# Moving the transposes of P ahead of the projections in a fused attention and MLP layer

### What is the reference?

```python
def attn(x, Wqkv, Wout, bout, ...):          # x: (8, 2048, 1024), 16 heads of 64, 8 chunks of 256 tokens
    q, k, v = split(x @ Wqkv.T)
    scores = einsum('bhnqd,bhnkd->bhnqk', qc, kc) * dh ** -0.5    # inside each chunk
    scores = scores * lam[None, :, :, None, :]   # lam: by head and position, a small MLP of log(pos)
    out = softmax(scores) @ vc
    return out @ Wout.T + bout
def ffn(x, Wr, W1, b1, W2, b2):              # only expert 7 of 8 is computed
    probs = softmax(x @ Wr.T)
    return (gelu(x @ W1[7] + b1[7]) @ W2[7] + b2[7]) * probs[:, 7:8]
x = layernorm(x + attn(x))
x = layernorm(x + ffn(x))
```

### What does the change do?

The call of `p_transpose` moves up, from behind the first projection group of the half step to in front of it. The order of the users of each PSUM bank stays as it was, and so do the programs of the other engines.

```diff
@@ -649,6 +649,8 @@
             u = i - 4
             if 0 <= u < NU:
                 score_unit(u)
+            if 0 <= u - 2 < NU:
+                p_transpose(u - 2)
             if not odd and g < NP:
                 q_unit(g)
             if odd:
@@ -656,8 +658,6 @@
                     v_unit(0)
                 if g + 1 < NP:
                     v_unit(g + 1)
-            if 0 <= u - 2 < NU:
-                p_transpose(u - 2)
             if not odd:
                 if g == 0:
                     w_transpose(1)
```

### What does the profiler show before the change?

The page is one execution under the profiler, slowest core; times in us unless marked ns, Lnnn a source line. Parts: engine busy times, 40 slices in busy tenths (PEclk is TensorE's granted clock), DMA queues, the critical chain, the costliest instruction groups (busy, mean ns, idle before and its releaser), DMA issues.

```text
span 871.1 us, 14293 instructions; the slowest of 8 cores (863.1 to 871.1 us)
## 1 busy us (share of the span) xinstructions
PE 796.3 (91%) x4586; PEld 382.4 (44%) x4672; DVE 372.3 (43%) x681; ACT 306.7 (35%) x835; POOL 216.4 (25%) x389
## 2 busy tenths in 40 slices
PE   4771898999999899968999999999999999999996
PEld 2440444444444344434444444444444444444443
DVE  1231565667777577675651443003440034500233
ACT  4130455555555555544223112331113311133210
POOL 5211555666655456565100000000000000000000
PEclk9795999999999999988999999999999999999999
DMA  9998989999999799899739012000220002200021
GB/s 117 102 145 136 151 122 131 130 132 122 133 129 141 126 134 134 161 246 217 243 130 330 28 70 96 1 1 25 73 79 18 1 1 97 72 25 1 1 97 49
DMA packets 35560, 90.36 MB, mean 104 GB/s; under 512 B 4792, under 2 KB 4952, under 8 KB 33952
## 3 DMA queue, kind: packets, MB, share of 16 engines
q1 hardware_dynamic: 19184, 59.99, 29.2%
q0 software_dynamic: 16128, 29.37, 25.9%
q10 hardware_dynamic: 176, 0.07, 0.0%
HBM read 100.82 MB, written 33.69 MB: 154 GB/s over the span
## 4 chain that ended last, share of the span: by engine, by line
PE 73%; DMA 17%; issue 3%; DVE 3%; ACT 1%; POOL 1%; SPq 1%; DVEq 0%; ACTq 0%; POOLq 0%
PE b_ps L423 28%; PE sc_ps L423 27%; PE av_ps L423 8%; DMA z1d<-xring 7%; PE tr_ps L423 6%; DMA xnat<-x 5%; DMA wnat<-wqkv 3%; PE tr_ps L563 2%; DMA xring<-x 2%; DVE nm L864 1%; PE tr_ps L440 1%; ACT pex L816 1%; SPq L328 1%; PE b_ps L440 1%; POOL wnat L351 1%
## 5 line engine op out<-in xcount | busy, mean ns | idle before, releaser
L423 PE MATMUL sc_ps<-x1T,w1r 128*128 128x512 bf16 x751 | 167.2, 379 | 1.0 <-issue 0.2
L816 ACT ACTIVATE pex<-sc_ps,nm 128x256 bf16<-128x256 f32 x256 | 119.8, 479 | 134.9 <-DVE nm L864 110.6
L394 POOL TENSOR_SCALAR pex<-pex,rr 128x256 bf16<-128x256 bf16 x256 | 118.0, 474 | 149.8 <-DVE rr L898 149.5
L811 ACT ACTIVATE hT<-sc_ps,b1col 128x512 bf16<-128x512 f32 x128 | 87.8, 687 | 174.8 <-PE sc_ps L423 174.8
L423 PE MATMUL b_ps<-xT,wqkvT 128*128 128x512 bf16 x489 | 120.7, 389 | 4.8 <-issue 2.3
L423 PEld LDWEIGHTS sc_ps<-x1T,w1r 128*128 128x128 bf16 x768 | 74.8, 98 | 89.5 <-issue 0.5
L423 PE MATMUL b_ps<-w2sb,hT 128*128 128x512 bf16 x502 | 111.3, 379 | 0.5
L1029 DVE SCALAR_TENSOR_TENSOR xres<-bbc,p,xres 128x1024 f32<-128x1024 f32 x16 | 20.5, 1280 | 155.1 <-ACT xres L845 155.1
L864 DVE TENSOR_REDUCE nm<-sc_ps 128x4 f32<-128x1024 f32 x64 | 77.2, 1206 | 0.3 <-issue 0.3
L423 PEld LDWEIGHTS b_ps<-w2sb,hT 128*128 128x128 bf16 x512 | 50.2, 98 | 60.3
L423 PEld LDWEIGHTS b_ps<-xT,wqkvT 128*128 128x128 bf16 x512 | 47.0, 99 | 57.3 <-issue 13.4
(11 more groups left out here) (103 smaller groups left out, 696.1 us busy)
## 6 DMA issues: line engine op xcount, KB each, us to landing
w1img<-w POOLq DMA_DIRECT2D x32, 256.0 KB, 25.1
w2img<-w POOLq DMA_DIRECT2D x32, 256.0 KB, 14.3
w2sb<-w2img SPq DMA_DIRECT2D x8, 1024.0 KB, 14.7
xres<-z1d SPq DMA_DIRECT2D x16, 512.0 KB, 3.4
out<-xres SPq DMA_DIRECT2D x32, 256.0 KB, 2.2
lams<-lamd SPq DMA_DIRECT2D x56, 128.0 KB, 13.8
xring<-x SPq DMA_DIRECT2D x14, 512.0 KB, 14.7
z1d<-xring SPq DMA_DIRECT2D x14, 512.0 KB, 16.3
```

The source lines that it names most:

```text
L394: k = e.tensor_scalar(q, q, rr[:, (u % 2) * 4 + j:(u % 2) * 4 + j + 1], 1.0, ALU.mult, ALU.mult)
L423: return e.matmul(out, lhsT, rhs, start=start, stop=stop, skip_group_check=True)
L811: e.activation(hT[:, f * 512:f * 512 + 512], sc_ps[:, (n % 4) * 512:(n % 4) * 512 + 512], AF.Gelu, bias=b1col[:, f:f + 1], scale=1.0).then ...
L816: return e.activation(pex[:, (u % 4) * 1024 + j * 256:(u % 4) * 1024 + j * 256 + 256], sc_ps[:, (u % 2) * 1024 + j * 256:(u % 2) * 1024 + ...
```

### How fast was the old version?

| what | value |
|---|---|
| time, median of 3 runs (lowest to highest) | 871.84 us (871.72 to 872.78) |
| the profiled execution, its own time | 872.65 us |
| its span on the slowest core | 871.1 us |
| TensorE matmul busy | 796.3 us, 91% |
| VectorE busy | 372.3 us, 43% |
| ScalarE busy | 306.7 us, 35% |
| GpSimd busy | 216.4 us, 25% |
| chain that ended last: TensorE, DMA | 73%, 17% of the span |
| TensorE busy from 210 to 250 us (attention) | 39.42 of 40 us |
| TensorE busy from 90 to 130 us (attention, early) | 35.38 of 40 us |

### Did it help?

The kernel now needs 3.0% more time.

The changed kernel took 897.5 us (median of 4 runs, 895.28 to 899.04) against 871.78 us for the kernel before (median of 4 runs): a ratio of 1.0295, with a 95% interval of 1.0268 to 1.0322. It is slower by 25.7 us.

What follows compares the result with a forecast made beforehand. TensorE was taken to bound the middle of attention. New stalls of 30 us, less 5.7 on P·V, less up to 4 on GpSimd's scaling, gave about +19 us: 890 us, range 878 to 899.

Steps and rivals of the forecast that it cites:

- the new stalls: TensorE in attention: P's moved-up transposes would wait for copies of x and x1 out of their shared PSUM bank, 30 us.
- two savings: TensorE in attention: 5.7 us less waiting at P·V, and up to 4 us less waiting for GpSimd's scaling.
- VectorE's order as part of the stall: VectorE copies the shared bank out only after its reciprocals, for x tiles also after statistics; x1 wait about 1.2 us.
- The size of the stalls: P's transposes behind x1 and x tiles: 11 us for x1, 13 and 6 us for x, 30 us in sum.
- Nine x1 tiles: P's transposes behind nine x1 tiles would wait about 1.2 us each with the handover, 11 us in all.
- the step from which the forecast read its 1.2 us: An x1 step before the change: scores began at 344.86 and took 0.39, the tile's copy ended at 346.23.
- Twelve x tiles: P's transposes behind x tiles: seven would wait 1.8 us each, 13 us, and five early ones 1.2 us, 6 us.
- The step that failed: Seven early odd steps with only a weight transpose between P's transposes and P·V: P·V's waits, 5.7 us, would go.
- The other saving: TensorE's one wait for GpSimd's scaling, 3.8 us, would shrink when TensorE comes later, saving up to 4 us.
- The rival: VectorE, freed of waiting for P's transposes, empties the bank in time; only 5.7 us remain, 866 us; faster given 0.06.

### Why was the prediction right, and which of its terms were not?

The forecast was slower, 890 us with a range of 878 to 899; measured were 897.5 us against 871.8. The direction and the mechanism held. That the range held, with 1.5 us to spare, is partly luck, because errors in the sum cancelled: the new stalls were put about 7 us too high (30 forecast, 23 measured), two savings about 8 us too high (5.7 and up to 4 forecast, 1.3 measured), and about 6 us came on top for which the forecast had no term. Its terms add up to 20 us; it says 19, and 890 us is 18 above the time before.

**The main cause is a PSUM bank that the transposes of P share with those of x and x1.** A tile of x or x1 is transposed into it at the end of a half step, and VectorE copies it out late in its own order. Before, a projection group of 1.9 us stood between; moved up, P's transposes have only the scores, 0.39 us, to cover the copy. On the slowest core they waited 15.2 us for x and 8.8 us for x1, and TensorE, the engine that bounds this stage, never gets it back. Moving the transposes up only behind such tiles (22 of 57 steps) took 898.5 us, the full loss; moving them up everywhere else took 873.4 us; the kernel before took 870.3 beside both. The Trainium skill (Perfetto Trace Analysis, Optimization Strategy) says that one gap which keeps returning on the engine that should be full can mean that PSUM lacks room for the next tile; this trace agrees, with a gap of 0.5 to 2.1 us behind each of the 21 tiles that share the bank with P. No run here gave P a bank of its own.

- **VectorE's order as part of the stall: right.** The forecast said that the copy comes late because it stands behind reciprocals and statistics. With the copies put ahead of these, the kernel took 886.3 us beside 870.3 for the kernel before: the loss fell from 25.7 to 16.0 us. By the profiles, 7.6 us of the difference stand in the steps behind a tile and 1.7 in the lower clock of half step 38, which goes with it; another 1.5 is in half steps 17 and 18, which the edit does not touch. The other part of each stall, about 0.8 us a tile, is what the copy (0.69 us) and its handovers (0.1 and 0.26 us) leave beyond the scores' 0.39 us. The copy there starts 0.1 us behind the tile's transposes, so an earlier place on VectorE has little left to win.
- **The size of the stalls: 30 us forecast, 23 measured.** Nine x1 tiles at 1.2 us were put at 11 us; the steps grew by 0.78 to 1.07 us, 8.8 us in all. In the step from which the forecast read its 1.2 us, the copy started 0.68 us after the scores; moved, it started 0.45 us after them. Twelve x tiles were put at 19 us; the steps behind eleven of them grew by 14.4 us, four by 0.99 and seven by 1.34 to 1.65 (half step 38 without its lower clock). The twelfth stands right behind the wait for the load of x: P's transposes wait 0.51 us there, and the length of that step varies by more than this from core to core.
- **The step that failed: 5.7 us saved on P·V.** In the early odd half steps, which transpose weights on both sides of P·V, P·V waited for the copy of P, and that wait did go. But right behind P·V stands a second weight transpose, which needs the copy of the first one. Both waits ran at the same time, and only the later end counts. The timeline of the changed kernel on core 0 shows it in step 15:

```profile
137.79 0.61 PE L440 MATMUL b_ps<-identbf,wnat 128*128 128x128 bf16 x8
138.33 0.41 PE L423 MATMUL av_ps<-pts,vtok 128*64 128x256 bf16 x4
139.61 0.61 PE L440 MATMUL b_ps<-identbf,wnat 128*128 128x128 bf16 x8 [0.87 <-DVE woT L946]
```

  P·V starts at once, and the weight transpose behind it waits 0.87 us. Over eight such steps on the slowest core these waits are 5.8 us: the wait moved one unit down. Six of the steps gained 0.22 us each, 1.3 us in place of 5.7.
- **The other saving, up to 4 us on the wait for GpSimd's scaling, did not show in the time.** Before, one core of eight had this wait, 3.8 us in half step 48, where GpSimd itself had stood 7.79 us for a load of x; with the clock at half behind it that step took 10.78 us there and 5.22 on the other seven cores. After the change no core has it. But the time is that of the slowest core, and that core stood above the median core by 3.5 us before (median of 12 runs) and by 4.1 after (median of 4).
- **Not foreseen: TensorE at half clock, and a pause.** Half step 38 took 8.2 us on five of eight cores and 6.53 on three: on the five the granted clock fell to 0.50 right after the wait, on the three it stayed at 1.00. In half step 42 the same happened on three cores, 8.46 us against 6.78. And steps 17 and 18 grew by 4.3 us: a pause inside a run of transposes, with the clock at half behind it. With the 4.3 us and the 1.7 of half step 38, about 6 us, the sum is 23.2 - 1.3 + 6.0 = 27.9 us; the median of the eight spans in the profiled executions grew by that much, from 865.1 to 893.0 us, and the time, which is that of the slowest core, by 25.7. The agreement is closer than such a sum of medians deserves.

The rival, that VectorE would run far enough ahead to have the bank empty (866 us), fell. VectorE's wait for P's transposes did go, from 37.3 us to 5.6, but what it does between the copy of P and the copy of the tile needs TensorE's projections: on core 0 in attention its waits for their results grew from 55 us to 103. Behind each of the 21 tiles the copy was still unfinished when the scores ended.

### What carries over to other kernels?

Before moving a group up on a full engine, look at what the previous user of its output bank leaves behind: the moved group inherits the round trip (copy plus two handovers) that the unit it jumps over was covering. A wait that a profile shows is worth its time only if the next unit in order would not have waited as long; look for the second wait that runs beside it. Check too that the instruction named as the releaser is one that the waiting one needs: in half step 38 the profile named the scaling of the next unit, which had ended by chance just before. Where most steps of a loop are alike and a few are not, moving the work only in one kind of step tells at once which of them pays.

### What did the runs show of the hardware?

TensorE seems to stand still for a load of instructions. At the end of half step 17, between the seventh and the eighth of eight transposes, it pauses at the same place in the program before and after the change, and no semaphore releases it. The timeline of core 0 after the change; one line on the DMA queue that carries instructions, from 149.4 to 150.6 us (packets, MB, share of 16 engines); and the windows (busy us of TensorE, its weight load, VectorE, ScalarE and GpSimd, then granted clock, DMA share, GB/s):

```profile
148.99 0.55 PE L440 MATMUL b_ps<-identbf,wnat 128*128 128x128 bf16 x7 [0.71 <-DVE woT L946]
152.01 0.27 PE L440 MATMUL b_ps<-identbf,wnat 128*128 128x128 bf16 x1 [2.48 <-issue]
```

```profile
q8 instruction: 1, 0.02, 5.4%
```

```profile
148.00:150.00 2.00, 0.83 (x11) 0.47 (x10) 0.69 (x1) 1.56 (x6) 0.08 (x1) 1.00 0.94 162
150.00:152.00 2.00, 0.00 (x0) 0.00 (x0) 0.00 (x0) 0.00 (x0) 0.00 (x0) 0.82 1.10 235
152.00:154.00 2.00, 1.91 (x14) 1.14 (x14) 1.61 (x3) 0.00 (x0) 0.67 (x2) 0.50 0.71 81
...
158.00:160.00 2.00, 2.00 (x15) 0.79 (x13) 0.25 (x1) 1.06 (x6) 0.03 (x1) 0.98 0.92 198
```

All engines stand still from 150 to 152 us while DMA moves 235 GB/s; then the clock is at 0.50, which is 1.2 GHz, and two projection groups that take 3.62 us at full clock take 5.78. One packet of 16,384 bytes on the instruction queue moves from 149.50 to 150.54, and the eighth transpose starts 1.47 us after its end. On all eight cores of the changed kernel the pause, 2.2 to 3.6 us, ends 1.2 to 1.6 us after such a packet; before, four cores have it, 1.4 to 2.5 us, and it ends 1.4 to 1.5 us after the packet. Where the packet came early there is no pause: on core 3 before, it had landed 3.2 us ahead of the eighth transpose. In the five kernels' profiles all 35 pauses of TensorE of over 0.8 us that no semaphore ends (after the first 60 us) end 0.6 to 1.6 us after a packet of this queue. The trace does not name the engine whose instructions the queue carries, so that TensorE waits for this load is read from the timing alone. The Trainium skill (Advanced Engine Details and Errata, ISA Cache) says that an engine holds its program in cache lines of 256 instructions, 16 KB each; the size of these packets agrees. Why the packet comes later after the change is not shown.

The clock does not answer to a wait alone. In half step 38 all eight cores of the changed kernel waited 1.8 to 1.9 us ahead of P's transposes. On core 0 the clock fell to 0.50 right behind that wait and the next two groups took 5.24 us; on core 2 it stayed at 1.00 and they took 3.62.
